# Halves of the next batch's inputs made by GpSimd in place of VectorE and ScalarE

## The chip, the cores and the metric

The kernel runs on one core of a Trainium2 chip. The metric is the device time of one execution in microseconds (us). Five engines work side by side, each on its own queue of instructions: TensorE (PE; its weight loads are listed as PEld), VectorE (DVE), ScalarE (ACT), GpSimd (POOL) and SyncE (SP, which here issues most DMAs). They meet only at semaphores: an instruction or a wait names a semaphore and a count, and another engine's finished instruction raises it.

## The reference

The input `x` has four batches of 512 tokens of width 512; the context has 1601 rows of width 128 for each batch. All arithmetic is float32.

```
x = x + attention(layernorm(x), ctx)      # 16 heads
x = x + ffn(layernorm(x))                 # 8 experts, the best 2 of each token, projection, RMS norm

q     = rope(layernorm(x) @ Wq_h @ w_kc_q_h) @ W_qr_h       # 512 x 64
kv    = rope(ctx)                                           # 1601 x 128, once for a batch
k     = kv @ W_kr_h                                         # 1601 x 64
attn  = softmax(q @ k.T)                                    # 512 x 1601
out  += (attn @ kv) @ w_kc_kv_h.T @ Wo_h
```

So each batch needs, before its first head, its normed tokens turned (`xnT`), its rotated context rows as they are (the values, `kvl`) and the same rows turned (`kvT`).

## The kernel before, in words

A float32 product is made of three products of halves: each operand is split into a high half (the operand rounded to PE's one-pass float32 type) and a low half (the operand less its high half), and high x high, high x low and low x high are summed. The high half is mostly made by ScalarE (`hi`, L867), the low half by VectorE (`low`, L1092) or GpSimd (`low`, L442). Every tensor that PE multiplies therefore exists as a pair, `name_hi` and `name_lo`.

The attention stage runs 64 heads, 16 for each of four batches, one after the other. Each engine runs its own function `head(at)` for each head, so the order of the work is written out by hand, once for each engine. A head has four query tiles t of 128 tokens. For each tile, PE makes scores in four chunks of some 400 keys into four banks (`scores`, L627 and L628); VectorE takes the maximum of each chunk (L1266) and the negated maximum of the tile (`shift`, L1271); ScalarE writes the exponentials (`exps`, L984), which also frees the chunk's score bank; PE turns the exponentials (L643), ScalarE and VectorE split them (`turn_hi`, `turn_lo`: `eT_hi`, `eT_lo`); PE multiplies them by the values (`context`, L664). Between these stand the next head's products: its queries in three steps (`chain_a`, `chain_b`, `chain_c`), rotary sums on GpSimd (`rope`, L464: `straight<-straight,turned_q`), the keys of the head after, and the outputs of the head before. The products between share one bank, `item_bank`.

While a batch is worked on, its heads prepare the inputs of the next batch, one part in each of the heads 2 to 13; the last batch has no next one, and its heads do none of this. There are 12 parts: four tiles of tokens, and four groups of context rows with two parts each, one that rotates the rows (the values) and one that turns them. The groups have 4, 4, 4 and 1 tiles of 128 rows. All parts go through one buffer, `next_in`, and one pair, `ahead`, and from there by DMA to DRAM. `at.turns()` is the number of a head's turning part or None; 24 of the 36 parts turn, 12 rotate.

In a head that turns, PE transposes `next_in` into `item_bank` after its second query tile has begun (`turn_part`, L705 to L713). ScalarE makes the high half from `item_bank` (`part_hi`, L940), VectorE the low half (`part_low`, L1239), and PE waits for that low half before `chain_b` writes `item_bank` again (`part_taken`, L715). SyncE stores both halves near the end of the head (`store_part`, L284, which waits for `pro_lo` or `kv_lo`) and then loads the next part (`load_part`).

In a head that rotates, GpSimd makes the rotation in place in `next_in` (`rotate_part`, L474, five instructions) ahead of its rotary sums. ScalarE makes the high half of the values after the second tile's exponentials have been turned, ahead of `chain_hi` (which makes `qr_hi`) and of the third tile's exponentials (`values_hi_part`, L948, called at L1037). GpSimd makes the low half as its last instruction of the head (`values_low_part`, L489). The two halves of `ahead` lie over the memory of the rotation's tables and products, `next_trig` and `next_t`.

GpSimd's order in a head is, before the change: the halves of the next head's rotary weights (`rotary_low`: `wr_lo`, `wc`), `wo_lo`, the rotation if there is one, two rotary sums (which wait for VectorE's products, `rope_mult`), `wk_lo`, the low halves of the queries and a third sum, `wq_lo`, and the values' low half.

After attention the expert stage runs; the change does not touch it.

Of the kernel before, what the change touches and what calls it, by code (L numbers as in the profile page):

```python
# [17 lines left out]
ACT = mybir.ActivationFunctionType  # L18
# [3 lines left out]
P = 128  # L22
# [6 lines left out]
ST = S // P  # L29
KD = D // P  # L30
# [3 lines left out]
GROUPS = [range(4 * g, min(4 * g + 4, LT)) for g in range(4)]  # L34
# [77 lines left out]
def attention(nc, mem, sem, x, kv, w_first, w_keys, w_fold, fold_o, rope_q, rope_k, x1_dram, x1_stored,  # L112
# [102 lines left out]
    made_o, copied_o, o_stored = sem("made_o"), sem("copied_o"), sem("o_stored")  # L215
    wk_hi, wk_lo = sem("wk_hi"), sem("wk_lo")
    kr_ready, kr_hi, kr_lo = sem("kr_ready"), sem("kr_hi"), sem("kr_lo")
    first_kr_hi, first_kr_lo = sem("first_kr_hi"), sem("first_kr_lo")
    a_placed, b_placed = sem("a_placed"), sem("b_placed")
    wq_loaded, wr_loaded, wo_loaded = sem("wq_loaded"), sem("wr_loaded"), sem("wo_loaded")  # L220
    ident_zero, ident_ready, pad_ready = sem("ident_zero"), sem("ident_ready"), sem("pad_ready")
# [3 lines left out]
    part_stored, kvT_in, xnT_in = sem("part_stored"), sem("kvT_in"), sem("xnT_in")  # L225
    kv_mult, kv_roped, kv_hi, kv_lo = sem("kv_mult"), sem("kv_roped"), sem("kv_hi"), sem("kv_lo")
    pro_turned, pro_hi, pro_lo = sem("pro_turned"), sem("pro_hi"), sem("pro_lo")
    wq_hi, wq_lo, wo_hi, wo_lo = sem("wq_hi"), sem("wq_lo"), sem("wo_hi"), sem("wo_lo")
    wr_hi, wr_lo = sem("wr_hi"), sem("wr_lo")
    scores_ready, max_part, nmax_ready = sem("scores_ready"), sem("max_part"), sem("nmax_ready")  # L230
# [10 lines left out]
    with nc.Block() as block:  # L241
# [189 lines left out]
        def _(pool):  # L431
# [9 lines left out]
            def low(out, full, high):  # L441
                return nc.gpsimd.tensor_tensor(out, full, f32(high), ALU.subtract)  # L442
# [31 lines left out]
            def rotate_part(b, g):  # L474
                k, made = len(GROUPS[g]), (b - 1) * 4 + g
                trig = lambda which, lo, hi: (next_trig[:, which, 0:k, lo:hi].rearrange("p t (f o) -> p t f o", o=1)
                                              .broadcast_to([P, k, hi - lo, 2]))
                a, t = next_in[:, 0:k, :], next_t[:, 0:k, :]
                pool.wait_ge(kv_loaded, 32 + (made + 1) * 16)
                pool.wait_ge(rotary_in, 16 + (made + 1) * 16)  # L480
                nc.gpsimd.tensor_tensor(two(t[:, :, 0:hc]), two(a[:, :, hc:C]), trig(1, 0, fc), ALU.mult).then_inc(kv_mult, 1)
                nc.gpsimd.tensor_tensor(two(t[:, :, hc:C]), two(a[:, :, 0:hc]), trig(1, fc, hc), ALU.mult).then_inc(kv_mult, 1)
                pool.wait_ge(kv_mult, 3 + made * 3 + 2)
                nc.gpsimd.tensor_tensor(two(a), two(a), trig(0, 0, hc), ALU.mult).then_inc(kv_mult, 1)
                pool.wait_ge(kv_mult, 3 + made * 3 + 3)
                nc.gpsimd.tensor_tensor(a[:, :, 0:hc], a[:, :, 0:hc], t[:, :, 0:hc], ALU.subtract).then_inc(kv_roped, 1)
                nc.gpsimd.tensor_tensor(a[:, :, hc:C], a[:, :, hc:C], t[:, :, hc:C], ALU.add).then_inc(kv_roped, 1)

            def values_low_part(b, g):  # L489
                k, made = len(GROUPS[g]), (b - 1) * 4 + g  # L490
                pool.wait_ge(kv_hi, 1 + made + 1)
                low(ahead[1][:, 0:k, :], next_in[:, 0:k, :], ahead[0][:, 0:k, :]).then_inc(kv_lo, 1)

            def head(at):
                n = at.n
                if at.has(1):
                    rotary_low(n + 1)
                if at.has(-1):
                    pool.wait_ge(wo_hi, n)
                    low(wo[1][:], wo_in[:], wo[0][:]).then_inc(wo_lo, 1)  # L500
                rotates = at.part is not None and at.part >= ST and (at.part - ST) % 2 == 0
                if rotates:
                    rotate_part(at.next_batch, (at.part - ST) // 2)
                if at.has(1):
                    rope(n + 1, 0)
                    rope(n + 1, 1)
                if at.has(2):
                    keys_low(n + 2, at.p)
                if at.has(1):
                    rope_low(n + 1, 0)  # L510
                    rope(n + 1, 2)
                    rope_low(n + 1, 1)
                    rope_low(n + 1, 2)
                if at.has(2):
                    first_low(n + 2)
                if rotates:
                    values_low_part(at.next_batch, (at.part - ST) // 2)

            first_low(0)
            rotary_low(0)  # L520
# [9 lines left out]
        def _(pe):  # L530
# [182 lines left out]
                mm.then_inc(pro_turned, 1)  # L713

            def part_taken(b, g):  # L715
                pe.wait_ge(pro_lo, b * 8 + g + 1)

            def head(at):
                n, nb = at.n, at.next_batch
# [145 lines left out]
        def _(act):  # L865
            def hi(out, in_):
                return nc.scalar.activation(out, in_, ACT.Copy)  # L867
# [69 lines left out]
                act.wait_ge(var_ready, b * 5 + 5)  # L937
                nc.scalar.activation(out[:], var[:], ACT.Sqrt).then_inc(root_ready, 1)

            def part_hi(b, g):  # L940
                act.wait_ge(pro_turned, b * 8 + (g + 1))
                u = g if g < 4 else 2 * g - 3
                if (b - 1) * PARTS + u > 0:
                    act.wait_ge(part_stored, ((b - 1) * PARTS + u) * 32)
                k = KD if g < 4 else len(GROUPS[g - 4])
                hi(ahead[0][:, 0:k, :].rearrange("p k c -> p (k c)"), item_bank[:, 0:k * P]).then_inc(pro_hi, 1)

            def values_hi_part(b, g):  # L948
                k, made = len(GROUPS[g]), (b - 1) * 4 + g
                act.wait_ge(kv_roped, 2 + (made + 1) * 2)  # L950
                hi(ahead[0][:, 0:k, :], next_in[:, 0:k, :]).then_inc(kv_hi, 1)

            def inputs_hi(g):
                act.wait_ge(pro_turned, g + 1)
# [10 lines left out]
            def head(at):  # L965
# [50 lines left out]
                turned(0, 0)  # L1016
                turned(0, 1)
                if at.turns() is not None:
                    part_hi(nb, at.turns())
                if at.last_in:  # L1020
                    keys_ahead_hi(at, 2)
                if later:
# [10 lines left out]
                    query_weights_hi(n + 2)  # L1033
                turned(1, 2)
                turned(1, 3)
                if at.part is not None and at.turns() is None:
                    values_hi_part(nb, (at.part - ST) // 2)  # L1037
                if after:
                    chain_hi(n + 1, 0)
                exps(2)  # L1040
# [49 lines left out]
        def _(dve):  # L1090
            def low(out, full, high):
                return nc.vector.tensor_tensor(out, full, f32(high), ALU.subtract)  # L1092
# [31 lines left out]
            def first_keys_lo(n, b, two, c, bank):  # L1124
                lo, width, _ = CHUNKS[c]
                for p in (0, 1):
                    own, other = slice(p * R, (p + 1) * R), slice((1 - p) * R, (2 - p) * R)
                    if p == 0:
                        dve.wait_ge(first_kr_hi, b * 4 + (c + 1))
                    else:  # L1130
                        dve.wait_ge(kr_hi, n * 2 + (c + 1))
                    low(kr[two][p][other, lo:lo + width], bank[own, 0:width],
                        kr[two][p][own, lo:lo + width]).then_inc((first_kr_lo, kr_lo)[p], 1)

            def keys_lo(at, i):
                dve.wait_ge(kr_hi, at.n * 2 + (i + 5))
# [99 lines left out]
                width = CHUNKS[c][1]  # L1236
                low(new_keys[1][:, 0:width], item_bank[:, 0:width], new_keys[0][:, 0:width]).then_inc(kr_lo, 1)

            def part_low(b, g):  # L1239
                dve.wait_ge(pro_hi, b * 8 + (g + 1))  # L1240
                k = KD if g < 4 else len(GROUPS[g - 4])
                flat = lambda t: t[:, 0:k, :].rearrange("p k c -> p (k c)")
                low(flat(ahead[1]), item_bank[:, 0:k * P], flat(ahead[0])).then_inc(pro_lo, 1)

            def inputs_low(g):
                dve.wait_ge(pro_hi, g + 1)
                if g < 4:
# [11 lines left out]
            def head(at):  # L1259
# [47 lines left out]
                    low(qk[1][:], item_bank[:], qk[0][:]).then_inc(qa_lo, 1)  # L1307
                turned(0, 0)
                turned(0, 1)
                if at.turns() is not None:  # L1310
                    part_low(nb, at.turns())
                maximum(1, 1)
                maximum(1, 2)
                maximum(1, 3)
# [749 lines left out]
```

## Time and profile before

| | |
|---|---|
| median of three runs | 2431.25 us (2425.92 to 2433.16) |
| profiled execution, its own time | 2433.45 us |
| its span, from the first to the last instruction | 2431.7 us |
| mean granted TensorE clock | 0.969 |
| VectorE busy | 2021.9 us, 83% of the span |
| ScalarE busy | 1660.3 us, 68% |
| GpSimd busy | 952.8 us, 39% |

Busy shares are means over the whole span. What an instruction is worth is read from the place where it stands: who waits behind it, and what that one would otherwise wait for. Matmuls are pipelined and the ends that the profile gives them are modelled, so PE's waits are read here at its weight loads.

### The profile page before, as it was taken

To read this page: it belongs to the slowest core of one execution; us is meant where nothing else is said; L and a number is where in the kernel's file an instruction comes from. 1 tells how busy PE (TensorE), PEld (TensorE's weight loads), DVE (VectorE), ACT (ScalarE), POOL (GpSimd) and SP (SyncE) were. 2 spreads that over 40 slices of the span, in tenths; PEclk is the share of its full clock that TensorE was granted. 3 is DMA by queue.
4 is the path that set the end of the run, shared out by engine and by line. 5 is a ranking of instruction groups with operands and counts; after the bars stand their busy time and mean duration, and the time that the engine had idled before them with its cause. 6 is when DMAs were issued, how large, how long until landed. Compare 5 with 4: busy or idle time off the path is not lost. (4 is left out here: it accounts for less than half of the span.)

```text
span 2431.7 us, 42697 instructions
## 1 busy us (share of the span) xinstructions
PE 2300.6 (95%) x14504; PEld 2066.3 (85%) x14504; DVE 2021.9 (83%) x4004; ACT 1660.3 (68%) x4302; POOL 952.8 (39%) x887
## 2 busy tenths in 40 slices
PE   4999999999999999999999999999999999759966
PEld 3788888988999999999999999999999999657754
DVE  5899888988999888899998888898988998664445
ACT  3777777777877777777777777777777777533333
POOL 1333444433334444433334443333333333124443
PEclk8999999999999999999999999999999999858988
DMA  3233333234333332234322222342222221635666
GB/s 130 65 83 86 88 94 89 71 118 115 93 81 84 83 83 73 84 104 123 82 76 74 81 78 69 117 124 57 55 55 53 57 54 29 247 113 192 223 205 203
DMA packets 146893, 242.71 MB, mean 100 GB/s; under 512 B 19380, under 2 KB 81976, under 8 KB 143864
## 3 DMA queue, kind: packets, MB, share of 16 engines
q1 hardware_dynamic: 140424, 217.16, 30.2%
q0 software_dynamic: 5680, 18.62, 2.7%
q10 hardware_dynamic: 576, 4.19, 0.4%
q8 instruction: 121, 1.98, 0.4%
q14 instruction: 92, 0.75, 0.1%
HBM read 141.33 MB, written 47.71 MB: 78 GB/s over the span
## 5 line engine op out<-in xcount | busy, mean ns | idle before, releaser
L867 ACT ACTIVATE eT_hi<-turn_bank 128x512 fp32r<-128x512 f32 (+1 forms) x1024 | 493.0, 516 | 464.5 <-PE turn_bank L643 457.8
L1266 DVE TENSOR_REDUCE mx<-score_bank 128x1 f32<-128x402 f32 (+1 forms) x1024 | 561.8, 567 | 101.9 <-PE score_bank L628 96.3
L1092 DVE TENSOR_TENSOR eT_lo<-turn_bank,eT_hi 128x512 fp32r<-128x512 f32 (+1 forms) x1024 | 571.0, 583 | 58.4 <-ACT eT_hi L867 49.6
L984 ACT ACTIVATE e<-score_bank,nmax 128x402 f32<-128x402 f32 (+1 forms) x1024 | 593.5, 595 | 8.4 <-DVE nmax L1271 3.5
L643 PE MATMUL turn_bank<-ident,e 128*128 128x128 f32 (+1 forms) x3328 | 482.2, 273 | 2.0 <-DVE eT_lo L1092 1.6
L464 POOL TENSOR_TENSOR straight<-straight,turned_q 128x512 f32<-128x512 f32 x189 | 242.4, 1297 | 488.3 <-DVE turned_q L1102 475.8
L643 PEld LDWEIGHTS turn_bank<-ident,e 128*128 128x128 f32 (+1 forms) x3328 | 399.2, 140 | 33.1 <-DVE wo_in L1145 3.4
L627 PE MATMUL score_bank<-kr,qc_hi 128*128 128x402 f32 (+1 forms) x1024 | 389.5, 380 | 10.5 <-ACT e L984 5.1
L628 PE MATMUL score_bank<-kr,qc_lo 128*128 128x402 f32 (+1 forms) x1024 | 354.1, 346 | 0.0
L442 POOL TENSOR_TENSOR wr_lo<-wr_in,wr_hi 128x384 fp32r<-128x384 f32 x64 | 64.8, 1013 | 470.0 <-ACT wr_hi L867 470.0
L442 POOL TENSOR_TENSOR qr_lo<-straight,qr_hi 128x512 fp32r<-128x512 f32 x191 | 244.3, 1294 | 5.6 <-ACT qr_hi L867 5.6
L627 PEld LDWEIGHTS score_bank<-kr,qc_hi 128*128 128x128 f32 x1024 | 193.5, 189 | 59.1 <-ACT e L984 35.8
L664 PE MATMUL ctx_bank<-eT_hi,kvl_lo 128*128 128x256 f32 (+1 forms) x1664 | 230.6, 288 | 0.0
L664 PE MATMUL ctx_bank<-eT_hi,kvl_hi 128*128 128x256 f32 (+1 forms) x1664 | 227.4, 286 | 1.5 <-DVE eT_lo L1092 1.5
L664 PE MATMUL ctx_bank<-eT_lo,kvl_hi 128*128 128x256 f32 (+1 forms) x1664 | 225.5, 285 | 0.0
L664 PEld LDWEIGHTS ctx_bank<-eT_lo,kvl_hi 128*128 128x128 f32 (+1 forms) x1664 | 211.6, 188 | 11.5
L664 PEld LDWEIGHTS ctx_bank<-eT_hi,kvl_hi 128*128 128x128 f32 (+1 forms) x1664 | 209.6, 188 | 1.7 <-DVE eT_lo L1092 1.7
L984 ACT ACTIVATION_READ_ACCUMULATOR e<-score_bank,nmax 128x1 f32 x1024 | 209.7, 205 | 0.0
L664 PEld LDWEIGHTS ctx_bank<-eT_hi,kvl_lo 128*128 128x128 f32 (+1 forms) x1664 | 207.1, 189 | 0.0
L628 PEld LDWEIGHTS score_bank<-kr,qc_lo 128*128 128x128 f32 x1024 | 194.7, 190 | 11.2 <-issue 3.8
L442 POOL TENSOR_TENSOR wo_lo<-wo_in,wo_hi 128x512 fp32r<-128x512 f32 x64 | 82.8, 1294 | 287.3 <-ACT wo_hi L867 287.3
L1166 DVE SCALAR_TENSOR_TENSOR x<-turn_bank,recip,x 128x512 f32<-128x512 f32 x256 | 180.7, 746 | 11.2 <-PE turn_bank L535 6.8
(234 smaller groups left out, 4218.0 us busy)
## 6 DMA issues: line engine op xcount, KB each, us to landing
kr<-new_keys_hi SPq DMA_DIRECT2D x186, 100.5 KB, 2.2
kr<-new_keys_lo SPq DMA_DIRECT2D x186, 100.5 KB, 2.2
wr_in<-in_w_first SPq DMA_DIRECT2D x64, 288.0 KB, 2.8
wq_in<-in_w_first SPq DMA_DIRECT2D x64, 256.0 KB, 2.6
wo_in<-wo_scratch SPq DMA_DIRECT2D x48, 256.0 KB, 2.6
h_scratch<-h SPq DMA_DIRECT2D x39, 256.0 KB, 3.4
early_ew<-in_expert_w SPq DMA_DIRECT2D x8, 1024.0 KB, 12.8
kr<-new_keys_hi SPq DMA_DIRECT2D x62, 99.0 KB, 2.2
```

What stands on the lines that cost most here:

```text
L442: return nc.gpsimd.tensor_tensor(out, full, f32(high), ALU.subtract)
L464: nc.gpsimd.tensor_tensor(straight[:, m, :], straight[:, m, :], turned_q[:, m % 2, :], ALU.add).then_inc(rope_sum, 1)
L627: nc.tensor.matmul(score_bank[:, c, 0:width], q[0], k, start=True, stop=False)
L628: nc.tensor.matmul(score_bank[:, c, 0:width], q[1], k, start=False, stop=True).then_inc(scores_ready, 1)
L643: mm = nc.tensor.transpose(turn_bank[g % 2][0:rows, i, :], e32[:, lt * P:lt * P + rows], ident[:])
L664: mm = nc.tensor.matmul(out, kvl[kp][0:rows, lt, :], eT[half][ep][0:rows, lt, :], start=(part == 0 and lt == 0), stop=(part == 2 and lt == ...
L867: return nc.scalar.activation(out, in_, ACT.Copy)
L984: nc.scalar.activation(e32[:, lo:lo + width], score_bank[:, c, 0:width], ACT.Exp, bias=nmax[:, at.p, t:t + 1], accum_out=sums[:, at.p, t, ...
L1092: return nc.vector.tensor_tensor(out, full, f32(high), ALU.subtract)
L1166: nc.vector.scalar_tensor_tensor(x1[:, j, :], out, recip[:, p, j:j + 1], x1[:, j, :], ALU.mult, ALU.add).then_inc(op_done, 1)
L1266: nc.vector.tensor_reduce(mx[:, c:c + 1], score_bank[:, c, 0:CHUNKS[c][2]], AX.X, ALU.max).then_inc(max_part, 1)
```

## The change

The turned part is copied whole by ScalarE from `item_bank` back into `next_in` (`part_back`), which frees the bank: PE's `part_taken` waits for this copy alone (`part_out`). GpSimd then makes both halves of it from `next_in` (`part_halves`: a copy and a subtraction), after its rotation and ahead of its rotary sums, and waits for the part before to be stored. In the heads that rotate, GpSimd also makes the high half of the values, and both halves right behind the rotation (`values_halves`). ScalarE's `values_hi_part` and VectorE's `part_low` go. A semaphore of the first keys that nobody waited for (`first_kr_lo`) goes too.

```diff
-            def values_low_part(b, g):
+            def values_halves(b, g):
                 k, made = len(GROUPS[g]), (b - 1) * 4 + g
+                pool.wait_ge(kv_roped, 2 + (made + 1) * 2)
+                nc.gpsimd.tensor_copy(ahead[0][:, 0:k, :], next_in[:, 0:k, :]).then_inc(kv_hi, 1)
                 pool.wait_ge(kv_hi, 1 + made + 1)
                 low(ahead[1][:, 0:k, :], next_in[:, 0:k, :], ahead[0][:, 0:k, :]).then_inc(kv_lo, 1)
+
+            def part_halves(b, g):
+                pool.wait_ge(part_out, (b - 1) * 8 + g + 1)
+                u = g if g < 4 else 2 * g - 3
+                if (b - 1) * PARTS + u > 0:
+                    pool.wait_ge(part_stored, ((b - 1) * PARTS + u) * 32)
+                k = KD if g < 4 else len(GROUPS[g - 4])
+                nc.gpsimd.tensor_copy(ahead[0][:, 0:k, :], next_in[:, 0:k, :]).then_inc(pro_hi, 1)
+                pool.wait_ge(pro_hi, b * 8 + g + 1)
+                low(ahead[1][:, 0:k, :], next_in[:, 0:k, :], ahead[0][:, 0:k, :]).then_inc(pro_lo, 1)
...
                     rotate_part(at.next_batch, (at.part - ST) // 2)
+                    values_halves(at.next_batch, (at.part - ST) // 2)
+                if at.turns() is not None:
+                    part_halves(at.next_batch, at.turns())
                 if at.has(1):
                     rope(n + 1, 0)
...
-                if rotates:
-                    values_low_part(at.next_batch, (at.part - ST) // 2)
...
             def part_taken(b, g):
-                pe.wait_ge(pro_lo, b * 8 + g + 1)
+                pe.wait_ge(part_out, (b - 1) * 8 + g + 1)
...
-            def part_hi(b, g):
+
+            def part_back(b, g):
                 act.wait_ge(pro_turned, b * 8 + (g + 1))
-                u = g if g < 4 else 2 * g - 3
-                if (b - 1) * PARTS + u > 0:
-                    act.wait_ge(part_stored, ((b - 1) * PARTS + u) * 32)
                 k = KD if g < 4 else len(GROUPS[g - 4])
-                hi(ahead[0][:, 0:k, :].rearrange("p k c -> p (k c)"), item_bank[:, 0:k * P]).then_inc(pro_hi, 1)
-
-            def values_hi_part(b, g):
-                k, made = len(GROUPS[g]), (b - 1) * 4 + g
-                act.wait_ge(kv_roped, 2 + (made + 1) * 2)
-                hi(ahead[0][:, 0:k, :], next_in[:, 0:k, :]).then_inc(kv_hi, 1)
+                nc.scalar.activation(next_in[:, 0:k, :].rearrange("p k c -> p (k c)"), item_bank[:, 0:k * P], ACT.Copy).then_inc(part_out, 1)
...
                 if at.turns() is not None:
-                    part_hi(nb, at.turns())
+                    part_back(nb, at.turns())
...
-                if at.part is not None and at.turns() is None:
-                    values_hi_part(nb, (at.part - ST) // 2)
...
-            def part_low(b, g):
-                dve.wait_ge(pro_hi, b * 8 + (g + 1))
-                k = KD if g < 4 else len(GROUPS[g - 4])
-                flat = lambda t: t[:, 0:k, :].rearrange("p k c -> p (k c)")
-                low(flat(ahead[1]), item_bank[:, 0:k * P], flat(ahead[0])).then_inc(pro_lo, 1)
...
-                if at.turns() is not None:
-                    part_low(nb, at.turns())
```

## Rows read from the trace of the kernel before

**Rows 1.** The page, engines: busy us (share of the span) x instructions.
```profile
PE 2300.6 (95%) x14504; PEld 2066.3 (85%) x14504; DVE 2021.9 (83%) x4004; ACT 1660.3 (68%) x4302; POOL 952.8 (39%) x887
```
**Rows 2.** Grouped waits: engine line waited for: us in total, times, longest us.
```profile
PEld score_bank L627 <- ACT e L984: 35.8, 111, 1.8
```
**Rows 3.** Windows of three heads (rotating, turning, bare): busy us (x instructions), clock, DMA.
```profile
1282.00:1313.59 31.59, 31.59 (x210) 28.73 (x209) 28.28 (x57) 23.85 (x65) 17.31 (x18) 1.00 0.26 72
1313.59:1345.52 31.93, 31.90 (x214) 29.12 (x213) 28.71 (x58) 24.00 (x65) 12.13 (x11) 1.00 0.32 87
1786.17:1817.39 31.22, 31.22 (x210) 28.80 (x209) 28.07 (x57) 23.42 (x64) 12.14 (x11) 1.00 0.22 56
```
**Rows 4.** Timeline of ScalarE, rotating head: start us, us, engine, line, out<-in [idle before].
```profile
1298.11 0.62 ACT L867 ACTIVATE ahead_hi<-next_in 128x512 fp32r<-128x512 f32 x1
1298.63 0.62 ACT L867 ACTIVATE qr_hi<-straight 128x512 fp32r<-128x512 f32 x1
1299.15 0.58 ACT L984 ACTIVATE e<-score_bank,nmax 128x402 f32<-128x402 f32 x1
```
**Rows 5.** Timeline of PE's weight loads, rotating head, the first of three waits.
```profile
1299.87 0.19 PEld L627 LDWEIGHTS score_bank<-kr,qc_hi 128*128 128x128 f32 x1 [0.33 <-ACT e L984]
```
**Rows 6.** Timeline of ScalarE, turning head.
```profile
1322.73 0.76 ACT L867 ACTIVATE eT_hi<-turn_bank 128x512 fp32r<-128x512 f32 x2 [1.94 <-PE turn_bank L643]
...
1331.09 0.60 ACT L984 ACTIVATE e<-score_bank,nmax 128x402 f32<-128x402 f32 x1
```
**Rows 7.** Timeline of PE's weight loads, turning head.
```profile
1322.53 0.19 PEld L533 LDWEIGHTS item_bank<-qk_hi,wr_hi 128*128 128x128 f32 x1
...
1332.98 0.19 PEld L627 LDWEIGHTS score_bank<-kr,qc_hi 128*128 128x128 f32 x1 [0.28 <-ACT e L984]
```
**Rows 8.** Timeline of VectorE, rotating head.
```profile
1298.61 0.14 DVE L1271 TENSOR_REDUCE nmax<-mx 128x1 f32<-128x4 f32 x1
```
**Rows 9.** Timeline of VectorE, turning head.
```profile
1320.63 0.69 DVE L1092 TENSOR_TENSOR ahead_lo<-item_bank,ahead_hi 128x512 fp32r<-128x512 f32 x1
...
1323.36 0.89 DVE L1092 TENSOR_TENSOR eT_lo<-turn_bank,eT_hi 128x512 fp32r<-128x512 f32 x2 [0.20 <-ACT eT_hi L867]
...
1330.91 0.14 DVE L1271 TENSOR_REDUCE nmax<-mx 128x1 f32<-128x4 f32 x1
```
**Rows 10.** Groups of ScalarE by shape: xcount | busy us, mean ns | idle before us.
```profile
L867 ACT ACTIVATE ahead_hi<-item_bank 128x512 fp32r<-128x512 f32 x21 | 12.6, 599 | 3.2 <-PE item_bank L712 1.8
```
**Rows 11.** Groups of VectorE by shape.
```profile
L1092 DVE TENSOR_TENSOR ahead_lo<-item_bank,ahead_hi 128x512 fp32r<-128x512 f32 x21 | 14.5, 689 | 0.0
```
**Rows 12.** Timeline of GpSimd: the end of a rotation, then the turning head after.
```profile
1291.96 0.74 POOL L487 TENSOR_TENSOR next_in<-next_in,next_t 128x256 f32<-128x256 f32 x1
1296.42 2.54 POOL L464 TENSOR_TENSOR straight<-straight,turned_q 128x512 f32<-128x512 f32 x2 [3.72 <-DVE turned_q L1102]
...
1318.94 1.29 POOL L442 TENSOR_TENSOR wo_lo<-wo_in,wo_hi 128x512 fp32r<-128x512 f32 x1 [3.79 <-ACT wo_hi L867]
1328.72 2.55 POOL L464 TENSOR_TENSOR straight<-straight,turned_q 128x512 f32<-128x512 f32 x2 [8.49 <-DVE turned_q L1102]
```
**Rows 13.** Groups of GpSimd by shape.
```profile
L442 POOL TENSOR_TENSOR ahead_lo<-next_in,ahead_hi 128x512 fp32r<-128x512 f32 x9 | 11.7, 1296 | 0.0
L484 POOL TENSOR_TENSOR next_in<-next_in,next_trig 128x512 f32<-128x512 f32 x9 | 10.5, 1164 | 0.7
...
L432 POOL MEMSET qc_lo<- 64x512 f32 x1 | 0.5, 519 | 0.3 <-POOLq L2057 0.3
```
**Rows 14.** Timeline of SyncE's DMA issues, turning head.
```profile
1337.78 1.60 SPq L298 DMA_DIRECT2D kvT_scratch<-ahead_hi  x1
```
**Rows 15.** Groups of VectorE, 1288.63 to 1292.70 (rotation) and 1320.20 to 1324.30 (GpSimd idle).
```profile
L1092 DVE TENSOR_TENSOR eT_lo<-turn_bank,eT_hi 128x512 fp32r<-128x512 f32 x2 | 1.4, 685 | 0.2 <-ACT eT_hi L867 0.2
...
L1092 DVE TENSOR_TENSOR eT_lo<-turn_bank,eT_hi 128x512 fp32r<-128x512 f32 x2 | 1.4, 686 | 0.2 <-ACT eT_hi L867 0.2
```

More of the change, by code:

```diff
@@ L217, in attention @@
     kr_ready, kr_hi, kr_lo = sem("kr_ready"), sem("kr_hi"), sem("kr_lo")
-    first_kr_hi, first_kr_lo = sem("first_kr_hi"), sem("first_kr_lo")
+    first_kr_hi = sem("first_kr_hi")
     a_placed, b_placed = sem("a_placed"), sem("b_placed")
@@ L227, in attention @@
     pro_turned, pro_hi, pro_lo = sem("pro_turned"), sem("pro_hi"), sem("pro_lo")
+    part_out = sem("part_out")
     wq_hi, wq_lo, wo_hi, wo_lo = sem("wq_hi"), sem("wq_lo"), sem("wo_hi"), sem("wo_lo")
@@ L1131, in first_keys_lo @@
                         dve.wait_ge(kr_hi, n * 2 + (c + 1))
-                    low(kr[two][p][other, lo:lo + width], bank[own, 0:width],
-                        kr[two][p][own, lo:lo + width]).then_inc((first_kr_lo, kr_lo)[p], 1)
+                    made = low(kr[two][p][other, lo:lo + width], bank[own, 0:width], kr[two][p][own, lo:lo + width])
+                made.then_inc(kr_lo, 1)
             def keys_lo(at, i):
```

## The prediction

> **What bounds the kernel now.** The busy time per engine came first: TensorE (PE) is busy for 95% of the span [rows 1]. A busy PE can still be held back, so the grouped waits came next. In the attention stage PE waits for one thing often: the weight load of a score product waits for ScalarE's exponentials, which must empty the score bank, 111 times and 35.8 us in all [rows 2]. Then three heads were laid side by side, each from its first GpSimd instruction (`wr_lo`) to that of the next [rows 3]. The reader is to see three periods. A head of the last batch, which prepares nothing for a next batch, takes 31.22 us; one that turns a part takes 31.93 us; one that rotates four tiles of values takes 31.59 us, though PE executes exactly as many instructions in it as in the bare head (210).
>
> The 0.71 us of a turning head is PE's own work (four more transposes and the wait ahead of them), which the change leaves as it is. The 0.37 us of a rotating head is not PE's work, and the timelines say what it is. There ScalarE runs `ahead_hi<-next_in` at 1298.11 us, behind it `qr_hi` at 1298.63, and only then the first exponential of the third query tile, at 1299.15 [rows 4]. PE's score loads of the fourth tile wait behind these exponentials three times, 0.33 us the first time [rows 5]. The turning head, which has no such copy at that place, shows a single wait of 0.28 us [rows 7]. So what PE pays for is one ScalarE copy of 0.52 us (1298.63 less 1298.11), ahead of a chain that PE is just catching up with.
>
> **The change part by part.**
>
> *ScalarE loses the values' high half (12 times).* What is late next? The exponential needs the negated maximum, which VectorE ends at 1298.61 plus 0.14, 1298.75 [rows 8]. In the turning head the same maximum ends at 1330.91 plus 0.14, 1331.05 [rows 9], and the exponential starts at 1331.09, 0.04 us later [rows 6]. Without the copy, `qr_hi` starts at 1298.11 and frees ScalarE at 1298.63; the maximum plus 0.04 gives 1298.79, which is later and decides. The exponential starts at 1298.79 in place of 1299.15, 0.36 us earlier, not 0.52. The difference of the periods (0.37) says the same. Nine of the twelve rotating heads have four tiles: 9 x 0.36 = 3.2 us. The other three have one tile; I take a quarter: 3 x 0.09 = 0.3 us. Gain: 3.5 us.
>
> *ScalarE copies the turned part whole instead of rounding it.* The same instruction with another place to write: 599 ns before [rows 10], and I take the same after. Its wait for the stores of the part before moves to GpSimd. Cost 0; a tenth of its time more or less in 24 heads would be 1.4 us to either side, but ScalarE next waits 1.94 us for PE's transposes [rows 6], which covers it.
>
> *VectorE loses the low half (24 times).* It is 689 ns by itself [rows 11], from 1320.63 to 1321.32 in the head shown. Who gains? Right behind its maxima VectorE idles 0.20 us for ScalarE's `eT_hi` [rows 9], which runs from 1322.73 after 1.94 us of waiting for PE [rows 6]; the exponentials of that tile stand behind the same `eT_hi` in ScalarE's queue. PE does not wait for the half either: its next product in the shared bank loads at 1322.53 [rows 7], 1.2 us after the half has ended. So the freed time becomes idle time ahead of `eT_hi`, and I take 0. If it counted in full it would be 21 x 0.69 and, for three parts of one tile, a quarter of that each, 15.0 us faster: the far end, and a rival below. A cost below nothing has no place here, since an instruction goes and none comes.
>
> *GpSimd gains a copy and a low half in 24 turning heads.* It ends `wo_lo` at 1318.94 plus 1.29 = 1320.23 and then idles 8.49 us until the rotary sum at 1328.72 [rows 12]. ScalarE's copy is there by 1320.63, when today VectorE starts on it [rows 9]. No row shows GpSimd copying from SBUF to SBUF. From below: its write of 64x512 takes 519 ns; from above: its 128x512 subtraction, which reads two inputs, takes 1296 ns [rows 13]. I take 0.9 us, the middle, as a copy reads one input and writes as much as the subtraction does. With 1.30 for the low half and 0.16 for two waits on its own results (0.08 each, as the 0.7 us of idle time in nine rotations [rows 13]), 2.0 to 2.8 us end by 1323.4, five us before the sum. Behind the waits in GpSimd's queue stand the rotary sums and nothing that is due earlier. Cost 0.
>
> *GpSimd makes both halves of the values in 12 rotating heads, ahead of the rotary sums.* This is the tight place. The rotation ends at 1291.96 plus 0.74 = 1292.70 and the idle time is 3.72 us [rows 12]. The copy, the low half and the waits take 2.0 to 2.8 us, so 0.9 to 1.7 us of cover stay. The low half leaves the end of the queue. Cost 0; if the cover were gone, each us would delay the rotary sum, `qr_hi` and the exponentials of nine heads.
>
> The Trainium skill (GPSIMD Engine Reference, section 4.1, Engine selection) speaks against the change: elementwise work belongs on VectorE, since GpSimd is about half as fast with two inputs and near line rate with one. The trace agrees on the price: the same half takes 1296 ns on GpSimd and 689 ns on VectorE [rows 11, 13]. By the rule alone, with GpSimd's time on the path, 24 x 0.607 = 14.6 us would turn the sum from -3.5 into +11; by the rows of idle time it stays at -3.5, and GpSimd gets onto the path only in the way, and with the chance, of rival 3. The same page (section 3.1) gives 769 ns for a loop over 512 elements at its best; with it, an estimate, 1.5 us of cover would stay in a rotating head.
>
> *SyncE.* The halves of a turned part are stored at 1337.78 [rows 14], 14 us after GpSimd will have made them, so the later signal is covered. The values' store, today behind GpSimd's last instruction of the head, can only come earlier. Cost 0.
>
> **The sum.** -3.5 us. The profiled execution took 2433.45 us (its span is 2431.7), which gives 2430.0 for it. The median of the runs, 2431.25, is 2.2 us below, so 2427.8, and I forecast 2428 us.
>
> **The rivals.**
> 1. *No gain.* Something else comes late once the copy is gone, and the exponentials start where they did. For: ScalarE, VectorE and PE stand within 0.4 us of each other at this place. Against: the turning heads are the experiment already, with the same order and no copy, and show one wait in place of three. Time: 2431.
> 2. *VectorE's time counts.* For: it is busy 28.71 of 31.93 us in a turning head [rows 3], so it has little room. Against: the idle 0.20 us right behind the half. Time: 2427.8 - 15.0 = 2413; if a third counts, 2423.
> 3. *GpSimd comes late for the rotary sum* (the slower side). Place: nine rotating heads. It decides once the copy takes longer than 3.72 - 1.30 - 0.16 = 2.26 us plus what the sum can slip: it starts at 1296.42, takes half of 2.54, and `qr_hi` would want it at 1298.11, so 0.4, and 0.16 more until the maximum is there. That is 2.8 us, over twice the subtraction's row. A copy of 4 us costs 9 x 1.2 = 11 us: 2439. For: no row shows this copy, and GpSimd and VectorE might hold each other up. Against: with GpSimd rotating, VectorE's `eT_lo` take 685 ns, with GpSimd idle 686 [rows 15].
>
> **How the numbers follow.** Likeliest 0.72, rival 1 0.13, rival 2 (whole or in part) 0.09, rival 3 0.06. The runs of before lie between 2425.92 and 2433.16; with some 3 us of that spread to either side the likeliest case reaches from 2424 to 2431. Rival 1 takes it to 2434, the partial case of rival 2 to 2421. So 2421 to 2434. A measurement of this kernel can tell about 0.3%, 7.3 us, from no change: faster than 2424 has most of rival 2 and a tail of the likeliest, 0.13; slower than 2438.5 half of rival 3 and a tail, 0.05; the rest, 0.82, is no change that can be told.
>
> **What would show it.** Right: in the profile of the changed kernel a rotating head's period falls from 31.59 to about 31.22 while the turning head stays at 31.93; its score loads show one wait of about 0.28 us in place of three; PE's waits for the exponentials fall from 35.8 to about 30 us (two waits of some 0.3 us in nine heads); GpSimd's idle time ahead of the rotary sum is 0.9 to 1.7 us in rotating and some five us in turning heads; VectorE is busy about 15 us less and no turning head is shorter. Wrong: no idle time of GpSimd ahead of that sum, `eT_lo` above 690 ns, a turning head's period that moves by over 0.1 us, or a rotating head that stays at 31.59.

## The result, and the profile after

The changed kernel takes 2425.36 us (median of 22 runs, 2421.36 to 2431.18), the kernel before 2431.37 us (22 runs, 2425.92 to 2436.01). The ratio is 0.9978, with a 95% interval from 0.9971 to 0.9985: 5.3 us faster, between 3.7 and 7.1. (Here and below the ratio is taken over all runs; it is not the quotient of the two medians, which differ by 6.0 us.) Forecast were 2428 us and a gain of 3.5 us. The gain is smaller than the 0.3% that the prediction took as the limit of what can be told from no change, but 22 runs of each kernel tell it from zero. The profiled execution took 2423.50 us, its span is 2421.8.

The page of the kernel after, engines (busy us, share of the span, instructions), which answers to [rows 1]:

```profile
PE 2291.4 (95%) x14504; PEld 2061.9 (85%) x14504; DVE 2006.0 (83%) x3980; ACT 1654.8 (68%) x4290; POOL 999.8 (41%) x947
```

VectorE is busy 15.9 us less, GpSimd 47.0 us more. Neither number says anything about the time yet. The windows of the same three heads (rotating, turning, bare; their columns as in [rows 3]) do:

```profile
1278.16:1309.43 31.27, 31.27 (x210) 28.82 (x209) 28.07 (x57) 23.42 (x64) 17.90 (x19) 1.00 0.26 73
1309.43:1341.37 31.94, 31.91 (x214) 29.14 (x213) 28.07 (x57) 23.99 (x65) 14.00 (x14) 1.00 0.33 87
1781.39:1812.66 31.27, 31.27 (x210) 28.82 (x209) 28.07 (x57) 23.41 (x64) 12.12 (x11) 1.00 0.22 55
```

The reader is to see the periods. The rotating head has fallen from 31.59 us to 31.27, which is what the bare head takes in this execution. The turning head stands where it was, 31.94 against 31.93, although VectorE is busy 0.64 us less in it (28.07 against 28.71). In the rotating head ScalarE now runs, in its timeline:

```profile
1294.10 0.27 ACT L881 ACTIVATE eT_hi<-turn_bank 65x128 fp32r<-65x128 f32 x1 [0.86 <-PE turn_bank L657]
1294.28 0.62 ACT L881 ACTIVATE qr_hi<-straight 128x512 fp32r<-128x512 f32 x1
1294.95 0.60 ACT L991 ACTIVATE e<-score_bank,nmax 128x402 f32<-128x402 f32 x1
```

Against [rows 4] the copy is gone. `qr_hi` is followed by the exponential after 0.67 us, not after 0.52: ScalarE would be free earlier, and waits for the maximum. VectorE's timeline of the same place, then PE's weight loads:

```profile
1294.77 0.14 DVE L1270 TENSOR_REDUCE nmax<-mx 128x1 f32<-128x4 f32 x1
```

```profile
1296.27 0.19 PEld L641 LDWEIGHTS score_bank<-kr,qc_hi 128*128 128x128 f32 x1
1296.37 0.19 PEld L642 LDWEIGHTS score_bank<-kr,qc_lo 128*128 128x128 f32 x1
1296.84 0.19 PEld L641 LDWEIGHTS score_bank<-kr,qc_hi 128*128 128x128 f32 x1 [0.28 <-ACT e L991]
```

The maximum ends at 1294.91, the exponential starts 0.04 us later, and PE's score loads show one wait in place of the three of which [rows 5] has the first. The grouped waits say the same of the whole run, and answer to [rows 2]:

```profile
PEld score_bank L641 <- ACT e L991: 30.1, 92, 1.8
```

They were 35.8 us in 111 waits; two waits fewer in each of nine heads are 18 of the 19 that went.

To see where the whole time went, each execution is cut at the first exponential of its heads. The table gives, for twelve profiled executions (the kernels c1 to v2 are those of the experiments), the start (to the first exponential of head 0), heads 1 to 62, and the end (last head and expert stage), then the mean periods, from first exponential to first exponential, of the heads of the second and third batch whose part has four tiles, all in us. Head 0 (30.5 to 31.5 us) stands in no column.

| kernel | start | heads 1 to 62 | end | rotating head | turning head |
|---|---|---|---|---|---|
| before | 60.19 | 1976.94 | 363.81 | 31.59 | 31.93 |
| after | 58.74 | 1973.95 | 358.57 | 31.25 | 31.94 |
| c1, semaphore only | 60.24 | 1977.06 | 362.83 | 31.58 | 31.94 |
| c2, values only | 60.29 | 1973.49 | 358.17 | 31.24 | 31.92 |
| c3, parts only | 59.99 | 1977.13 | 359.88 | 31.58 | 31.93 |
| c4, the change again | 60.91 | 1973.53 | 357.55 | 31.24 | 31.92 |
| d1, ScalarE earlier | 59.99 | 1973.55 | 361.39 | 31.26 | 31.92 |
| d2, VectorE loaded | 59.72 | 1979.03 | 359.50 | 31.21 | 32.20 |
| d3, GpSimd + 3 copies | 59.99 | 1974.17 | 364.66 | 31.26 | 31.92 |
| d4, GpSimd + 6 copies | 60.49 | 1990.55 | 359.56 | 33.04 | 31.93 |
| v1, the change, turned later | 60.33 | 1967.90 | 358.05 | 31.25 | 31.70 |
| v2, d1, turned later | 59.62 | 1983.24 | 363.57 | 31.24 | 32.42 |

The column of the heads repeats to 0.5 us among kernels that should agree in it (1976.94, 1977.06, 1977.13; and 1973.95, 1973.49, 1973.53, 1973.55). The end differs by 7 us among kernels whose expert stage is the same program. So the heads are the place to read, and the spans, which differ by 9.9 us between before and after, are not.

### The profile page after: what moved, and what is told of

Its sections match the earlier page's. It is cut to its first block and busy times, and to the rows that moved or that the text cites. A ratio compares the mean times of both kernels' runs of the same rounds, so it can differ in the third digit from the quotient of the medians.

```text
span 2421.8 us, 42721 instructions
## 1 busy us (share of the span) xinstructions
PE 2291.4 (95%) x14504; PEld 2061.9 (85%) x14504; DVE 2006.0 (83%) x3980; ACT 1654.8 (68%) x4290; POOL 999.8 (41%) x947
## 5 line engine op out<-in xcount | busy, mean ns | idle before, releaser
L641 PEld LDWEIGHTS score_bank<-kr,qc_hi 128*128 128x128 f32 x1024 | 193.5, 189 | 54.6 <-ACT e L991 30.1
```

The costliest lines, as they stand in the source:

```text
L641: nc.tensor.matmul(score_bank[:, c, 0:width], q[0], k, start=True, stop=False)
```

## The experiments

**The change taken apart, and repeated.** Four kernels ran on one chip, with the kernel before between them. (So did the four of the next sections on a second chip and the last two on a third; times are compared within such a group.)

c1 keeps all arithmetic and makes the semaphore edit alone:

```diff
-    first_kr_hi, first_kr_lo = sem("first_kr_hi"), sem("first_kr_lo")
+    first_kr_hi = sem("first_kr_hi")
...
-                        kr[two][p][own, lo:lo + width]).then_inc((first_kr_lo, kr_lo)[p], 1)
+                made.then_inc(kr_lo, 1)
```

> The kernel before with only the change's semaphore edit (`first_kr_lo` goes, `part_out` is declared and used by nobody); all arithmetic as before. The profiled pair of before and after differs by 1.45 us ahead of the first exponential, 0.28 us in the first head and 5.2 us behind the last head, next to 3.0 us in the other heads. Theory A (the whole lasting gain is ScalarE's copy in the rotating heads; the rest is scatter between executions): 0 us, ratio 1.0000 within its interval. Rival B (the edit of the first keys shortens the start): -1.5 to -2 us, ratio 0.9993. Its profile also shows by how much the start and the expert stage of one program scatter: by A up to 5 us.

Measured: 2427.03 us against 2427.77, ratio 1.0001 (0.9991 to 1.0010); its start takes 60.24 us, before 60.19. Rival B falls by the start; the ratio alone would not exclude its 0.9993. The start of 58.74 us in the first profile of the changed kernel was not the edit's, and the change run again (c4) starts in 60.91.

c2 moves the values only:

```diff
                     rotate_part(at.next_batch, (at.part - ST) // 2)
+                    values_halves(at.next_batch, (at.part - ST) // 2)
...
-                if rotates:
-                    values_low_part(at.next_batch, (at.part - ST) // 2)
...
-                if at.part is not None and at.turns() is None:
-                    values_hi_part(nb, (at.part - ST) // 2)
```

> The kernel before, with only the values moved: GpSimd makes both halves behind the rotation, ScalarE none; the turned parts stay with ScalarE and VectorE as before. Theory A: rotating heads of 31.25 us, turning heads of 31.93, -3.1 us in all, ratio about 0.9987, the same as the whole change. Rival C (VectorE's freed time in the turning heads pays the part of the measured 5.3 us that the rotating heads do not show): -3.1 here too, and the other 2.3 us in the parts alone. Rival D (the gain is not from this place): 0.

Measured: 2424.58 us, ratio 0.9987 (0.9978 to 0.9996); heads 1 to 62 in 1973.49 us, 3.45 less than before; rotating heads 31.24, turning heads 31.92. That is the whole gain of the heads. PE's waits for the exponentials are 30.3 us in 93 waits.

c3 has the turned parts by GpSimd and the values as before (`part_back`, `part_halves` and `part_taken` of the change, `values_hi_part` and `values_low_part` of the kernel before):

```diff
             def part_back(b, g):
                 act.wait_ge(pro_turned, b * 8 + (g + 1))
+                if g >= 4:
+                    act.wait_ge(kv_lo, 1 + (b - 1) * 4 + g - 3)
```

> The change with the values as before (ScalarE makes their high half behind the second tile's turned exponentials, GpSimd the low half at the head's end); the turned parts by GpSimd, VectorE makes none. One wait of ScalarE on the values' low half of the head before is added, which is long over by then. Theory A: 0 us, ratio 1.0000, rotating heads still 31.6, turning heads 31.93, VectorE 15 us less busy. Rival C: -2.3 us, ratio 0.9990.

Measured: 2427.61 us, ratio 1.0000 (0.9991 to 1.0009); heads 1 to 62 in 1977.13 us; PE's waits for the exponentials are 35.5 us in 110 waits, as before. Taking 24 low halves from VectorE, which is 14.0 us less busy, bought nothing. Rival C falls.

c4 is the changed kernel again.

> The changed kernel once more, on the same chip as the three parts, so that they can be compared. Theory A: -3.1 us, ratio 0.9987, within the scatter of a median; the head periods of the profile as before to 0.05 us, the start and the expert stage different by microseconds. If the 5.3 us measured first are all of the change's: ratio 0.9978 again, and the sum of the parts must give it.

Measured: 2426.42 us, ratio 0.9994 (0.9985 to 1.0003); heads 1 to 62 in 1973.53 us. The heads repeat the gain, 3.4 us. The gain by the ratio is smaller than the first one, and its interval holds no change. Between the two measurements the changed kernel's median moved by 1.1 us and that of the kernel before by 3.6. Of the 5.3 us measured first, 3.0 to 3.5 are the heads'. For the other two no cause in the change was found: neither part has them (c2 and c3), nor the semaphore (c1), and the repetition did not show them. That they are scatter of the start and the end is likely by the table; it is not shown.

**The engine or the place?** d1 is the kernel before; it leaves the high half with ScalarE and moves only the call.

```diff
                 turned(1, 0)
+                if at.part is not None and at.turns() is None:
+                    values_hi_part(nb, (at.part - ST) // 2)
                 turned(1, 1)
...
                 turned(1, 3)
-                if at.part is not None and at.turns() is None:
-                    values_hi_part(nb, (at.part - ST) // 2)
```

> The kernel before, with one call moved: ScalarE still makes the values' high half, but between the first and the second turned group of the second tile, where it idles over a us for PE's transposes, and no longer ahead of the rotary half and the third tile's exponentials. GpSimd and VectorE are untouched. Theory A (the place of the copy on ScalarE, not the engine that makes it, was the cost): rotating heads of 31.25 us, -3.1 us, ratio 0.9987, as much as the whole change. Rival (ScalarE's or VectorE's load in the head as a whole counts): no gain, 2431; or a part of it, if the second turned group comes late: rotating heads between 31.25 and 31.6.

Measured: 2426.91 us against 2428.66, ratio 0.9992 (0.9983 to 1.0001); heads 1 to 62 in 1973.55 us, rotating heads 31.26. ScalarE's timeline of such a head:

```profile
1290.95 0.60 ACT L867 ACTIVATE eT_hi<-turn_bank 128x512 fp32r<-128x512 f32 x1
1291.44 0.62 ACT L867 ACTIVATE ahead_hi<-next_in 128x512 fp32r<-128x512 f32 x1
1292.81 0.60 ACT L867 ACTIVATE eT_hi<-turn_bank 128x512 fp32r<-128x512 f32 x1 [0.74 <-PE turn_bank L643]
```

The reader is to see the 0.74 us of idle time behind the copy: here it stands in a wait for PE that would be there anyway. The kernel before shows that wait whole at the same place of a rotating head, 1.27 us:

```profile
1295.47 0.60 ACT L867 ACTIVATE eT_hi<-turn_bank 128x512 fp32r<-128x512 f32 x1 [1.27 <-PE turn_bank L643]
```

One moved call gives the heads what the whole change gives them, with ScalarE as busy as before (1660.1 us against 1660.3). The place of the copy was the cost, not ScalarE's load.

**The end of VectorE's cover.** d2 puts three reductions that nobody reads to where the low half stood, in the 24 turning heads of the change.

```diff
                 turned(0, 1)
+                if at.turns() is not None:
+                    for i in range(3):
+                        c = ((nb - 1) * 8 + at.turns()) * 3 + i
+                        nc.vector.tensor_reduce(spare[:, c:c + 1], cos_q[:, 0, :], AX.X, ALU.max)
                 maximum(1, 1)
```

> The change with three unused VectorE reductions of 512 columns (some 0.55 us each, 1.6 in all) put into the 24 turning heads at the place where the low half stood; their results are read by nobody. This looks for the end of the cover: the half that went was 0.61 us, and 0.2 us were idle behind it. Theory A: about 0.8 us fit; the rest delays the second tile's maximum and exponentials by up to 0.8 us, of which PE pays between none and all: 0 to 19 us slower than the change, turning heads of 31.95 to 32.8 us. Rival C (VectorE's time counts in full): 24 x 1.6 = 38 us slower than the change, turning heads of 33.5.

Measured: 2431.46 us, ratio to before 1.0010 (1.0002 to 1.0019). Turning heads take 32.20 us, 0.26 to 0.28 more than in the change; heads 1 to 62 are 5.1 to 5.5 us above the change. (The other heads of d2 are 0.03 to 0.06 us shorter, for which no cause was found.) VectorE's timeline of a turning head, first of the change, then of d2:

```profile
1316.41 0.57 DVE L1265 TENSOR_REDUCE mx<-score_bank 128x1 f32<-128x402 f32 x1
1317.71 1.05 DVE L1265 TENSOR_REDUCE mx<-score_bank 128x1 f32<-128x402 f32 x2 [0.73 <-PE score_bank L642]
1318.80 0.16 DVE L1270 TENSOR_REDUCE nmax<-mx 128x1 f32<-128x4 f32 x1
1319.15 0.89 DVE L1097 TENSOR_TENSOR eT_lo<-turn_bank,eT_hi 128x512 fp32r<-128x512 f32 x2 [0.19 <-ACT eT_hi L881]
```

```profile
1322.57 1.86 DVE L1313 TENSOR_REDUCE spare<-cos_q 128x1 f32<-128x512 f32 x3
1324.34 1.53 DVE L1266 TENSOR_REDUCE mx<-score_bank 128x1 f32<-128x402 f32 x3
1325.91 0.16 DVE L1271 TENSOR_REDUCE nmax<-mx 128x1 f32<-128x4 f32 x1
1325.98 0.87 DVE L1098 TENSOR_TENSOR eT_lo<-turn_bank,eT_hi 128x512 fp32r<-128x512 f32 x2
```

In the change 0.73 us are idle ahead of the maxima, for scores that PE makes behind its context product, and 0.19 us ahead of `eT_lo`. In d2 both idle times are gone. The first exponential of the tile in the change, and in d2, then a weight load of PE in d2:

```profile
1319.17 0.59 ACT L991 ACTIVATE e<-score_bank,nmax 128x402 f32<-128x402 f32 x1
```

```profile
1326.10 0.60 ACT L992 ACTIVATE e<-score_bank,nmax 128x402 f32<-128x402 f32 x1 [0.66 <-DVE nmax L1271]
```

```profile
1327.41 0.42 PEld L658 LDWEIGHTS turn_bank<-ident,e 128*128 128x128 f32 x4 [0.28 <-ACT e L992]
```

Counted from the place where the reductions were put in (1316.41 and 1322.57), the exponential starts after 2.76 us in the change and after 3.53 in d2. So of 1.77 us put in (1322.57 to 1324.34) 1.0 disappear in idle time, the exponentials are 0.77 us late, and PE pays 0.27 of it, with a wait of 0.28 us that the change does not have at this load. VectorE at 83% busy looks full, but here 0.6 us of its time cost nothing (c3) and 1.77 us cost 0.27. Sizes between were not run, so where the cost begins is not shown. Its time counted in full would have said 24 x 1.77 = 42 us.

**GpSimd's cover and the price behind it.** d3 and d4 repeat the copy of the values, three and six times more, each waiting for the one before.

```diff
-                nc.gpsimd.tensor_copy(ahead[0][:, 0:k, :], next_in[:, 0:k, :]).then_inc(kv_hi, 1)
-                pool.wait_ge(kv_hi, 1 + made + 1)
+                for i in range(4):
+                    nc.gpsimd.tensor_copy(ahead[0][:, 0:k, :], next_in[:, 0:k, :]).then_inc(kv_hi, 1)
+                    pool.wait_ge(kv_hi, 1 + made * 4 + i + 1)
```

> The change with the GpSimd copy of the values made four times over in place of once (the same data, each waits for the one before): 3 x 0.69 = 2.1 us more in each of the nine rotating heads with four tiles, where 1.70 us are idle and by the prediction 0.56 us more can slip. Theory A: the rotary sum starts 0.4 us later, nobody pays: 0 to +1 us against the change, rotating heads of 31.25 to 31.35. If the idle time is all the cover there is: 9 x 0.4 = 3.5 us slower than the change.

> The change with the GpSimd copy of the values made seven times over: 6 x 0.69 = 4.1 us more in each of the nine rotating heads with four tiles, 1.9 us beyond the 1.70 of idle time and the 0.56 that can slip. Theory A, and the price that the third rival was given: 9 x 1.9 = 17 us slower than the change, rotating heads of some 33.1 us. If GpSimd's lateness is taken up elsewhere (the products that wait for the rotary halves have cover of their own): less than 5 us.

Measured: d3 2427.14 us, ratio 0.9993 (0.9985 to 1.0002), heads 1 to 62 in 1974.17 us, rotating heads 31.26. d4 2442.98 us, ratio 1.0057 (1.0044 to 1.0070), heads 1 to 62 in 1990.55 us, rotating heads 33.04. GpSimd in a rotating head of d4, then ScalarE and PE's weight loads:

```profile
1301.93 4.68 POOL L494 CAST ahead_hi<-next_in 128x512 fp32r<-128x512 f32 x7
1306.69 1.29 POOL L443 TENSOR_TENSOR ahead_lo<-next_in,ahead_hi 128x512 fp32r<-128x512 f32 x1
1307.94 2.51 POOL L465 TENSOR_TENSOR straight<-straight,turned_q 128x512 f32<-128x512 f32 x2
```

```profile
1309.27 0.63 ACT L882 ACTIVATE qr_hi<-straight 128x512 fp32r<-128x512 f32 x1 [1.88 <-POOL straight L465]
```

```profile
1310.52 0.19 PEld L642 LDWEIGHTS score_bank<-kr,qc_hi 128*128 128x128 f32 x1 [1.81 <-ACT e L992]
```

The rotary sum has no idle time ahead of it, ScalarE waits 1.88 us for it, and PE waits 1.81 us for ScalarE: the chain that the third rival named, link by link. Six copies more are 4.07 us (4.68 less one of 0.61) and the heads pay 1.80, so the cover was 2.27 us. The idle time read 1.70, and 0.56 of slip, by which the sum may start later without harm, had been worked out: 2.26.

**A version that beats both.** The 24 turning heads still take 0.7 us more than a bare one. Part of it is a wait of PE for VectorE's `qk_lo` ahead of the four transposes, here in the change:

```profile
1315.10 0.42 PEld L726 LDWEIGHTS item_bank<-ident,next_in 128*128 128x128 f32 x4 [0.36 <-DVE qk_lo L1097]
```

The rest is taken to be the transposes themselves: 0.46 us stay in v1 (31.70 against 31.24), where no wait stands ahead of them. v1 is the change with the transposes behind the first third of the context product:

```diff
-                if part is not None:
-                    turn_part(n, nb, part)
                 if before:
                     context(n - 1, 1, 0, n == 1)
+                if part is not None:
+                    turn_part(n, nb, part)
```

> The change with PE's four transposes of the part put behind the first third of the context product (`context(n - 1, 1, 0)`, 1.6 us) in place of ahead of it. In the changed kernel these transposes still wait 0.36 us for VectorE's `qk_lo` in each of the 24 turning heads, and such a head takes 0.71 us more than a bare one, of which four transposes are 0.44. Theory: `qk_lo` is there before the context third is done, ScalarE's copy still ends some 0.3 us before PE's next product in the shared bank, and the 0.27 us go: turning heads of 31.67, 24 x 0.27 = 6.5 us faster than the change, heads 1 to 62 in 1967.2 us, ratio to the kernel before 0.9960. Rival: the copy now comes too late for that product or for the second tile's turned exponentials, and the wait only moves: 0 to 10 us slower than the change.

v2 makes the same move in d1, where VectorE still makes the turned part's low half.

> The same move of PE's transposes in the kernel in which ScalarE and VectorE still make the halves of the turned part (the values' high half stands in ScalarE's idle time, as in the run `d1_scalar_earlier`). Here PE may write the shared bank again only when VectorE's low half (0.69 us) is done as well, and that half also holds up the maxima of the second tile, by over a us. Theory: the wait for `qk_lo` goes (0.27 us), but PE waits some 0.4 us for the low half, and the later maxima cost up to 0.6 us more: turning heads of 32.1 to 32.6 us, 4 to 16 us slower than `d1_scalar_earlier`. So GpSimd's halves are what makes the move possible. Rival (the release of the bank has enough cover either way): 31.67 us here too, 6.5 us faster.

Measured: v1 2419.91 us against 2427.81, ratio 0.9969 (0.9958 to 0.9980); heads 1 to 62 in 1967.90 us, 9.0 below the kernel before and 5.6 to 6.0 below the change; turning heads 31.70 us. v2 2436.52 us, ratio 1.0031 (1.0020 to 1.0042); heads 1 to 62 in 1983.24 us, 9.7 above d1; turning heads 32.42. PE's weight loads of a turning head of v1, then of v2:

```profile
1313.90 0.47 PEld L726 LDWEIGHTS item_bank<-ident,next_in 128*128 128x128 f32 x4
...
1315.64 0.19 PEld L547 LDWEIGHTS item_bank<-qk_hi,wr_hi 128*128 128x128 f32 x1
```

```profile
1325.64 0.47 PEld L712 LDWEIGHTS item_bank<-ident,next_in 128*128 128x128 f32 x4
...
1327.76 0.19 PEld L533 LDWEIGHTS item_bank<-qk_hi,wr_hi 128*128 128x128 f32 x1 [0.36 <-DVE ahead_lo L1092]
```

The transposes have no wait ahead of them in either. In v1 ScalarE's copy out of the bank ends at 1315.25, 0.39 us ahead of the next product there (1315.64):

```profile
1314.65 0.60 ACT L958 ACTIVATE next_in<-item_bank 128x512 f32<-128x512 f32 x1 [1.45 <-PE item_bank L726]
```

In v2 that product waits 0.36 us for VectorE's half, which itself starts late and pushes the maxima, as VectorE's timeline of v2 shows:

```profile
1327.01 0.69 DVE L1092 TENSOR_TENSOR ahead_lo<-item_bank,ahead_hi 128x512 fp32r<-128x512 f32 x1 [1.24 <-ACT ahead_hi L867]
1327.62 1.52 DVE L1266 TENSOR_REDUCE mx<-score_bank 128x1 f32<-128x402 f32 x3
1329.18 0.16 DVE L1271 TENSOR_REDUCE nmax<-mx 128x1 f32<-128x4 f32 x1
```

PE's waits for the exponentials grow in that head of v2 from one (0.28 us) to three (0.28, 0.17, 0.28). So the part of the change that brought nothing by itself allows the next step: the bank is free after one copy, and VectorE is out of the chain. These two effects were not taken apart, and it was not tried whether VectorE could make the half from the copied part later in the head.

## Why the prediction came out as it did

*What bounds the kernel* held: the place was three score loads behind ScalarE's copy in the rotating heads, and they became one; PE's waits for the exponentials fell from 35.8 to 30.1 us, where about 30 was forecast.

*ScalarE's high half, -3.5 us.* The trace gives 3.0 to 3.5 for the heads, and c2 and d1 tie it to this copy. In the nine heads the step is 0.34 us where 0.36 was worked out, and what is late next is the maximum, 0.04 us ahead of the exponential, as named. In the three heads with one tile it is 0.04 on average, hardly above the scatter, where 0.09 was scaled.

*ScalarE's copy of the turned part, 0.* It takes 598 ns, before 599, and c3 shows no cost.

*VectorE's low half, 0.* The size was right and the place of the cover only half right. The prediction said that the freed 0.6 us turn into idle time ahead of `eT_hi`. They turn into 0.73 us ahead of the maxima, waiting for PE's scores, and the wait for `eT_hi` stays at 0.19 (before 0.20): with the half gone, VectorE meets a limit that the trace of before does not show as a wait, since the half itself filled it. The grouped waits of before and of after show 21 waits more, as many as there are heads that turn four tiles:

```profile
DVE mx L1266 <- PE score_bank L628: 96.3, 124, 1.7
```

```profile
DVE mx L1265 <- PE score_bank L642: 112.6, 145, 1.8
```

With the values alone moved (c2) they stay at 96.1 us and 124 waits; with the parts alone (c3) they are 113.0 and 145. PE's order of work would have told it. Before the change PE loads the weights of these scores at 1321.23, 0.6 us after VectorE would have been free at 1320.63:

```profile
1321.23 0.19 PEld L627 LDWEIGHTS score_bank<-kr,qc_hi 128*128 128x128 f32 x1
```

*GpSimd's copy.* It was the term without a row. It takes 610 ns (128x512), under the 0.9 us taken and inside the bounds of 519 and 1296. GpSimd's groups after:

```profile
L503 POOL CAST ahead_hi<-next_in 128x512 fp32r<-128x512 f32 x21 | 12.8, 610 | 8.8 <-ACT next_in L958 8.8
L493 POOL CAST ahead_hi<-next_in 128x512 fp32r<-128x512 f32 x9 | 5.5, 611 | 0.6
```

and the idle time that is left ahead of the rotary sum, in a rotating and then a turning head, which answers to [rows 12]:

```profile
1292.58 2.54 POOL L465 TENSOR_TENSOR straight<-straight,turned_q 128x512 f32<-128x512 f32 x2 [1.70 <-DVE turned_q L1107]
...
1324.51 2.55 POOL L465 TENSOR_TENSOR straight<-straight,turned_q 128x512 f32<-128x512 f32 x2 [6.09 <-DVE turned_q L1107]
```

1.70 us is the upper end of the 0.9 to 1.7 forecast. 6.09 is a us more than the five, which had been worked out with the slowest copy of its range. The prediction took 769 ns from the Trainium skill (GPSIMD Engine Reference, section 3.1) for an estimate of 1.5 us of cover; this copy takes less, and the measurement decides. The rule of the Trainium skill (GPSIMD Engine Reference, section 4.1, Engine selection), about twice the time on GpSimd for two inputs, fits the price and does not decide here. The 21 low halves of four tiles went from 689 ns on VectorE to 1285 on GpSimd (the mean of all 30 such halves after the change), and c3 shows that they cost nothing where GpSimd idles.

*The sum and its size.* 2428 was forecast and 2425.36 measured, inside the range. The step from the sum to the median is the weak one. The heads gave what was worked out, but the start and the expert stage move by microseconds from one execution to the next, so a forecast of 3 us can be checked in the heads and hardly in the median. The 2.6 us between forecast and median are of the size of that scatter, and for some 2 us of the first gain no cause in the change was found.

*The rivals.* No gain: refuted by the heads. VectorE's time counts: refuted by c3 for the 0.6 us moved; d2 shows that 1.77 us more in each turning head would have counted, with 0.27. GpSimd late: it did not happen (d3 has room for three copies more), and d4 shows the mechanism as described, with 2.27 us of cover beyond the copy, where the prediction's 2.8 us less the copy's 0.61 make 2.2.

## What to carry to other kernels

Cut a long execution into its repeating units and compare units that differ by one piece of work: 31.59 against 31.22 us with the same number of PE instructions named the cost before anything was changed. Price a freed instruction by what its engine next waits for, not by its engine's busy share: 15 us of VectorE's time were worth nothing, and one 0.52 us copy on the less busy ScalarE was worth 0.34 us in each of nine heads. Before work is moved to another engine, try the same engine a few calls earlier, where it waits anyway (d1); and look at what the move frees besides time, as a bank that is released earlier can allow a better order (v1).

## What the hardware showed that was not expected

A GpSimd copy of 128x512 float32 with rounding takes 610 ns, less than half of its two-input subtraction (1285 ns) and less than VectorE's subtraction (689 ns). VectorE's `eT_lo` takes 683 ns in the changed kernel while GpSimd rotates, copies and makes a low half (1284.7 to 1291 us), against 686 with GpSimd idle [rows 15], so the added GpSimd work held up none of these:

```profile
L1097 DVE TENSOR_TENSOR eT_lo<-turn_bank,eT_hi 128x512 fp32r<-128x512 f32 x3 | 2.0, 683 | 0.2 <-ACT eT_hi L881 0.2
```
